# Re-placing the value projections and feed-forward matmuls around the scores in a software-pipelined local-attention network on one core

### What does this kernel compute?

```python
def attn_layer(x, Wqkv, qs, ksc, Wo):
    q, k, v = jnp.split(x @ Wqkv, 3, -1)            # 16 heads of 64
    q = l2norm(q) * qs
    k = l2norm(k) * ksc
    q = q * cos * scale + rotate_half(q) * sin * scale
    k = k * cos * inv + rotate_half(k) * sin * inv
    out = local_attention(q, k, v)                   # windows of 32, each sees itself and the one before
    return out.transpose(0, 2, 1, 3).reshape(b, n, INNER) @ Wo

def ffn_layer(x, g, bln, W1, b1, W2, b2):
    xn = (x - mu) / jnp.sqrt(var + 1e-05) * g + bln
    a, gate = jnp.split(xn @ W1 + b1, 2, -1)
    return a * jax.nn.gelu(gate, approximate=False) @ W2 + b2

for i in range(DEPTH):                               # DEPTH = 6
    x = attn_layer(shift_tokens(x), ...) + x
    x = ffn_layer(shift_tokens(x), ...) + x
```

### Which lines change?

The value projections, their copies out of PSUM, and some matmuls of the feed-forward part and output projection move to other places in the steps. On TensorE no work of the turn before (out_proj 4, centre, gate 2, outer 2) stands ahead of the scores any more in the steps with t = 1; it goes behind the values of that step or of the one before. Four value projections (0,4), (1,2), (1,4) and (0,1) run in PA at the end of the t = 1 steps; the ones that stood ahead of the scores in step 12 and at the end of steps 8, 13 and 18 are gone from there. `proj(jk, 1)` of t = 0 stands right behind the values. ScalarE makes four of the ten copies of V instead of three (VectorE six instead of seven), in other steps, and issues the three GELUs with their table loads at the end of step 12 instead of 11.

```diff
--- before.py
+++ after.py
@@ -175,8 +175,8 @@
         finished = sig("finished", JOBS)
         perm = [sig(f"perm{j}", 128) for j in range(JOBS)]
         v_done = [sig(f"v_done{i}", TIMES) for i in range(2)]
-        v_dve = [sig("v_dve0", 3), sig("v_dve1", 4)]
-        v_act = [sig("v_act0", 2), sig("v_act1", 1)]
+        v_dve = [sig(f"v_dve{i}", 3) for i in range(2)]
+        v_act = [sig(f"v_act{i}", 2) for i in range(2)]
         s_done = sig("s_done", NS)
         maxed = sig("maxed", NS)
         exps = sig("exps", NS)
@@ -202,8 +202,8 @@
         h_ready = sig("h_ready", 3)
         w2_done = sig("w2_done", 1)
 
-        V_READY = [[(v_act, 1), (v_dve, 1), (v_dve, 2), (v_act, 2), (v_dve, 3)],
-                   [(v_dve, 1), (v_dve, 2), (v_act, 1), (v_dve, 3), (v_dve, 4)]]
+        V_READY = [[(v_dve, 1), (v_act, 1), (v_dve, 2), (v_dve, 3), (v_act, 2)],
+                   [(v_dve, 1), (v_dve, 2), (v_act, 1), (v_dve, 3), (v_act, 2)]]
 
         def v_ready(half, w, turn):
 
@@ -444,13 +444,15 @@
                         square(jq, 0, tq)
                     if t == 4 and tq:
                         inverse_norm(jq, tq)
-                    if n == 8 and now:
+                    if n == 1 and now:
+                        v_copy(0, 4, PA, now)
+                    if n == 6 and now:
                         v_copy(1, 2, PA, now)
-                    if n == 13 and nxt:
-                        v_copy(0, 0, PA, nxt)
-                    if n == 18 and nxt:
-                        v_copy(0, 3, PA, nxt)
-                    if prev and n == 11:
+                    if n == 11 and now:
+                        v_copy(1, 4, PA, now)
+                    if n == 16 and nxt:
+                        v_copy(0, 1, PA, nxt)
+                    if prev and n == 12:
                         gates(prev)
 
                 nc.scalar.preload_act_table_set("natural_log_exp_and_others")
@@ -574,27 +576,19 @@
 
 
                     if t == 0 and tk:
-                        pe.wait_ge(*{0: v_ready(0, 4, tk), 5: v_ready(1, 1, tk), 10: v_ready(1, 3, tk), 15: v_ready(0, 1, tk)}[n])
+                        pe.wait_ge(*{0: v_ready(0, 3, tk), 5: v_ready(1, 1, tk), 10: v_ready(1, 3, tk), 15: v_ready(0, 0, tk)}[n])
                         proj(jk, 0, tk, PB)
-                    if n == 1 and prev:
-                        out_proj(4, prev, None)
-                    if n == 6 and prev:
-                        centre(prev)
-                    if n == 11 and prev:
-                        gate(2, prev)
-                    if n == 16 and prev:
-                        outer(2, prev)
+                    if n == 2 and now:
+                        if fresh:
+                            pe.wait_ge(*split.nth(2 * SPLIT_V[1] + 2, Turn(now.layer, 0, 1)))
+                        pe.wait_ge(*v_ready(0, 4, now))
+                        v_proj(1, 0, PA, now)
                     if n == 7 and prev:
                         if now:
-                            pe.wait_ge(*prods.nth(2 * jk + 2, tk))
+                            pe.wait_ge(*v_ready(1, 2, now))
                         variance(prev)
-                    if n in (2, 12) and now:
-                        if fresh and n == 2:
-                            pe.wait_ge(*split.nth(2 * SPLIT_V[1] + 2, Turn(now.layer, 0, 1)))
-                        pe.wait_ge(*prods.nth(2 * jk + 2, tk))
-                        v_proj(1, {2: 0, 12: 4}[n], PA, now)
                     if n == 17 and nxt:
-                        pe.wait_ge(*prods.nth(2 * jk + 2, tk))
+                        pe.wait_ge(*v_ready(0, 1, nxt))
                         v_proj(0, 2, PA, nxt)
                     if t == 3 and tq:
                         if jq or not tq.first:
@@ -602,7 +596,9 @@
                         proj(jq, 1, tq, PB)
                     if t == 4 and tq:
                         pe.wait_ge(*prods.nth(2 * jq + 2, tq))
-                        v_proj(*{4: (1, 1), 9: (1, 3), 14: (0, 1), 19: (0, 4)}[n], PB, tq)
+                        if n == 14 and new is not None:
+                            pe.wait_ge(*split.nth(2 * SPLIT_V[0] + 2, Turn(new, 0, 1)))
+                        v_proj(*{4: (1, 1), 9: (1, 3), 14: (0, 0), 19: (0, 3)}[n], PB, tq)
 
 
                     if now:
@@ -611,6 +607,9 @@
                         values(m, tm)
 
 
+                    if t == 0 and tk:
+                        pe.wait_ge(*finished.nth(jk, tk))
+                        proj(jk, 1, tk, PA)
                     if t == 1 and tk:
                         sumsq(jk, tk)
                     if t == 2 and tq:
@@ -625,45 +624,33 @@
                         if n == 7 and prev:
                             pe.wait_ge(*lnv.nth(1, prev))
                         if n == 7 and not prev:
-                            pe.wait_ge(*prods.nth(2 * jk + 2, tk))
+                            pe.wait_ge(*v_ready(1, 2, now))
                         if n == 12 and now:
                             pe.wait_ge(*v_ready(1, 4, now))
                         if n == 17:
                             pe.wait_ge(*v_ready(0, 2, nxt))
                         proj(jq, 0, tq, PA)
                     if t == 4 and tq:
-                        if n == 9:
-                            pe.wait_ge(*v_ready(1, 2, now))
-                        if n == 14:
-                            pe.wait_ge(*v_ready(0, 0, nxt))
-                        if n == 19:
-                            pe.wait_ge(*v_ready(0, 3, nxt))
                         sumsq(jq, tq)
 
 
-                    if now and n in (17, 18, 19):
-                        out_proj(n - 17, now, prev)
+                    if t == 1 and tk:
+                        pe.wait_ge(*prods.nth(2 * jk + 2, tk))
+                        v_proj(*{1: (0, 4), 6: (1, 2), 11: (1, 4), 16: (0, 1)}[n], PA, tk)
+                    if now:
+                        for p in {18: (0, 1), 19: (2,)}.get(n, ()):
+                            out_proj(p, now, prev)
                     if prev:
-                        for p in {0: (3,), 2: (5,), 3: (6, 7)}.get(n, ()):
+                        for p in {0: (3,), 1: (4,), 2: (5,), 3: (6, 7)}.get(n, ()):
                             out_proj(p, prev, None)
-                        if n in (8, 9):
+                        if n == 5:
+                            centre(prev)
+                        if n in (8, 9, 10):
                             gate(n - 8, prev)
                         if n in (12, 13, 14):
                             value(n - 12, prev)
-                        if n == 15:
-                            outer(0, prev)
-                            outer(1, prev)
-                    if t == 0 and tk:
-                        pe.wait_ge(*finished.nth(jk, tk))
-                        proj(jk, 1, tk, PA)
-                    if n == 8 and now:
-                        pe.wait_ge(*prods.nth(2 * jq + 1, tq))
-                        v_proj(1, 2, PA, now)
-                    if n in (13, 18) and nxt:
-                        if n == 13 and new is not None:
-                            pe.wait_ge(*split.nth(2 * SPLIT_V[0] + 2, Turn(new, 0, 1)))
-                        pe.wait_ge(*prods.nth(2 * jq + 1, tq))
-                        v_proj(0, {13: 0, 18: 3}[n], PA, nxt)
+                        for c in {15: (0, 1), 16: (2,)}.get(n, ()):
+                            outer(c, prev)
 
                 pe.wait_ge(*split.nth(12, Turn(0, 0, 1)))
                 turns(pe, step)
@@ -799,8 +786,6 @@
                         products(jk, 1, tk)
                     if n == 2 and now:
                         v_copy(1, 0, PA, now)
-                    if n == 12 and now:
-                        v_copy(1, 4, PA, now)
                     if n == 17 and nxt:
                         v_copy(0, 2, PA, nxt)
                     if t == 3 and tq:
@@ -818,7 +803,7 @@
                     if t == 3 and tq:
                         products(jq, 1, tq)
                     if t == 4 and tq:
-                        v_copy(*{4: (1, 1), 9: (1, 3), 14: (0, 1), 19: (0, 4)}[n], PB, tq)
+                        v_copy(*{4: (1, 1), 9: (1, 3), 14: (0, 0), 19: (0, 3)}[n], PB, tq)
                     if n == 9 and nxt:
                         shift(nxt, now)
                     if new is not None:
```

### What does the profiler show before the change?

One profiled execution on the slowest core, in us unless ns is written; L12 is line 12 of the kernel. 1 busy time (PEld: TensorE's weight loads), 2 busy tenths in 40 slices (PEclk: granted clock), 3 DMA queues, 4 the chain that ended last, 5 costly groups with the idle time before them and its releaser, 6 DMA issues. The chain is left out here.

```text
span 6508.4 us, 104407 instructions
## 1 busy us (share of the span) xinstructions
PE 5528.5 (85%) x31008; PEld 3051.2 (47%) x31008; DVE 4359.4 (67%) x6942; ACT 3728.3 (57%) x11798; POOL 2596.1 (40%) x2011
## 2 busy tenths in 40 slices
PE   6777777677777999899998999899998999899997
PEld 2333333222224555555555555555555555555553
DVE  6667666433335777777777777777777777777775
ACT  3344434223224676667666666666666666666775
POOL 1111222000003555455555555555555555555553
PEclk9888888777768999999999999999999999999998
DMA  0000000000002222222222222222222222222122
GB/s 37 0 0 0 0 0 0 20 0 0 0 0 81 49 48 49 53 54 48 48 53 50 51 47 49 53 54 47 49 48 56 51 48 48 55 53 48 46 47 65
DMA packets 160227, 244.42 MB, mean 38 GB/s; under 512 B 51280, under 2 KB 51280, under 8 KB 158928
## 3 DMA queue, kind: packets, MB, share of 16 engines
q1 hardware_dynamic: 159696, 238.08, 14.9%
HBM read 30.26 MB, written 6.29 MB: 6 GB/s over the span
## 5 line engine op out<-in xcount | busy, mean ns | idle before, releaser
L323 POOL TENSOR_TENSOR c_Pb<-c_Pb,c_rs 96x512 f32<-96x512 f32 (+1 forms) x960 | 996.9, 1038 | 1406.6 <-DVE c_rs L717 1406.6
L385 ACT ACTIVATE c_Pb<-c_S,c_nb 96x128 f32<-96x128 f32 (+1 forms) x3840 | 1344.0, 358 | 233.1 <-DVE c_nb L708 233.0
L724 DVE COPY c_PTs<-c_S 128x384 f32<-128x384 f32 (+1 forms) x960 | 558.4, 582 | 708.0 <-PE c_S L506 707.0
L396 ACT ACTIVATE c_OT<-c_PO 128x192 f32<-128x192 f32 (+1 forms) x960 | 326.5, 340 | 1072.5 <-PE c_PO L520 1072.0
L335 POOL TENSOR_TENSOR c_rot<-c_tAB 128x1024 f32<-128x1024 f32 x384 | 908.8, 2367 | 0.8 <-DVE c_tAB L687 0.8
L708 DVE TENSOR_REDUCE c_nb<-c_S 96x4 f32<-96x512 f32 (+1 forms) x960 | 656.6, 684 | 239.7 <-PE c_S L496 237.9
L329 POOL TENSOR_TENSOR c_sqs<-c_sq 128x512 f32<-128x512 f32 x384 | 487.6, 1270 | 702.5 <-ACT c_sq L363 702.5
L385 ACT ACTIVATION_READ_ACCUMULATOR c_Pb<-c_S,c_nb 96x1 f32 (+1 forms) x3840 | 756.2, 197 | 0.0
L496 PE MATMUL c_S<-c_QK 64*96 64x128 f32 (+1 forms) x7680 | 667.4, 293 | 0.0
L506 PEld LDWEIGHTS c_S<-c,c_Pb 96*128 96x128 f32 (+1 forms) x3840 | 440.7, 143 | 387.8 <-issue 232.4
L520 PE MATMUL c_PO<-c_PTs,c_V 128*64 128x96 f32 (+1 forms) x7680 | 556.5, 266 | 20.1 <-issue 19.4
(11 more groups left out here) (264 smaller groups left out, 10917.1 us busy)
## 6 DMA issues: line engine op xcount, KB each, us to landing
c_QK<-c_F SPq DMA_DIRECT2D x3072, 64.0 KB, 2.0
c_stage<-in_w_heads SPq DMA_DIRECT2D x36, 256.0 KB, 2.9
c_WT<-in_w_tails SPq DMA_DIRECT2D x6, 537.5 KB, 4.5
b_W<-in_w_level SPq DMA_DIRECT2D x1, 3133.0 KB, 10.3
a_W<-in_w_level SPq DMA_DIRECT2D x1, 3078.0 KB, 10.3
c_WT<-in_w_tails SPq DMA_DIRECT2D x6, 512.0 KB, 3.7
x<-in_x SPq DMA_DIRECT2D x1, 2048.0 KB, 7.4
x_kept<-x SPq DMA_DIRECT2D x1, 2048.0 KB, 6.3
```

Of the source, the lines that this page charges most:

```text
L323: nc.gpsimd.tensor_tensor(p, p, r, ALU.mult).then_inc(*p_ready.up())
L385: e = nc.scalar.activation(Pb[0:m, n % 3, i, :], S[0:m, 2 * (n % 2) + r, c * SPAN_K:(c + 1) * SPAN_K], ACT.Exp, bias=nb[0:m, n % 2, i:i + ...
L724: nc.vector.tensor_copy(PTs[:, n % 2].rearrange("p (b c) q -> p b c q", b=2)[:, :, :, 0:m], S[:, b:b + 2, 2 * SPAN_K:].rearrange("p b (c q ...
```

### How fast was the old version?

| what | value |
|---|---|
| time, median of 3 (lowest to highest) | 6510.61 us (6501.51 to 6510.81) |
| the profiled execution's own time | 6510.61 us |
| its span in the profile | 6508.4 us |
| TensorE busy over the span | 5528.5 us (85%) |
| VectorE / ScalarE / GpSimd busy | 67% / 57% / 40% |
| in the network, 4000 to 4500 us: TensorE busy | 451.23 of 500.00 us, granted clock 0.98 |
| the same stretch: VectorE / ScalarE / GpSimd busy | 370.16 / 337.80 / 261.67 us |
| one turn there (a second hidden-layer matmul L548 to the next turn's, 4001.84 to 4091.86) | 90.02 us |

### What was expected?

TensorE's own list was taken to set the pace. Lost cover 4.4, less 0.8 for GpSimd's sums and 0.9 for the GELUs, gave 2.7 us a turn, times 48 about 130 us: 6640 us, range 6540 to 6710.

### Did it help?

Run time went up by 5.2%.

The changed kernel takes 6844.0 us (median of 4, 6840.63 to 6852.91) against 6506.7 us (median of 4: the three runs told of above and one more): ratio 1.0521, 95% interval 1.0503 to 1.0540. It is 337 us slower, where 130 us slower was forecast, with 6710 us as the upper bound.

A forecast was written before the change was run, and what follows sets the result against it.

The forecast's parts named there:

- Lost cover: t = 1 steps and step 12: matmuls moved from under VectorE's copy cost full time, about 4.4 us a turn.
- GpSimd's sums: The moved order gives GpSimd's sum time, so its 0.4 us wait, twice a turn, goes: 0.8 us gained.
- The value projections as mere work: Step 12: a value projection about the filler's size is taken out, one of five 0.87 us costs a turn.
- The GELUs: Step 13's 1.7 us hidden-product wait shrinks; the burst's new place eats most, leaving about 0.9 us gained a turn.
- The clock, 0.98, should hold: TensorE's granted clock was expected to stay at 0.98 after the change.

### Why was the forecast right in direction and wrong in size?

**The main cause.** TensorE's list is served in order, and the change leaves it idle more often: 13.2 us a turn against 7.9 in the network. Behind the longest of these waits its clock falls as well. Three parts were separated by experiment:

- The clock. Filling the empty wait of step 14 with useless matmuls won back 99 us, as TensorE no longer fell to 1.2 GHz there.
- The handover of the PSUM bank PA. Letting VectorE instead of ScalarE copy four value projections out of it won back 77 us, or 62 us on top of the first.
- Lost cover: matmuls that ran while TensorE had to wait anyway now take their full time. With both edits 6682.5 us remain, 171 us over the kernel before measured beside it (6511.9 us), and this is mostly lost cover. Moving the fillers alone (four matmul groups that ran under a copy by VectorE) cost 140 us, and in step 12 the scores of the changed kernel wait 0.78 us where a value projection used to run, 0.78 x 48 = 37 us.

That 140 + 37 = 177 us come near 171 is not a measurement of lost cover alone: the 140 us hold a new wait for finished features, and the 171 us hold 0.4 us a turn in step 7 for VectorE's copy. By edit, the moved value projections weigh most: alone they cost 278 us, the moved fillers 140 us, and the moved GELUs alone made the kernel 36 us faster.

**Lost cover: right, with one wait missed.** The prediction said that a filler of 0.87 us runs wholly under VectorE's copy of the probabilities, that the scores can't start sooner without it, and that GpSimd's sums would no longer be waited for. The copy lets the scores start 1.15 us after the transposes without the filler; with it they started after 1.20 us. The sums are gone from the waits. The four fillers, less the sums, were put at 4 x 0.87 - 0.8 = 2.7 us a turn; moved alone they cost 140 / 48 = 2.9. About 0.8 us of this is the wait of two projections for their features (63.3 us in the stretch, against 37.3 before), which the prediction didn't have, so the two numbers agree partly by luck.

**The value projections as mere work: the step that failed.** The prediction charged them only for the cover lost in step 12, 0.87 us a turn, as if four projections in other places cost the same as before. Moved alone they cost 278 us, 5.8 us a turn. It did not follow the bank. Each of the four now ends a step with t = 1 in PA, and in three of these four places PA is wanted again right after the next transposes. ScalarE's copy stands behind the exponentials and 1.4 us of inverse norm, so the variance matmul of step 7 waits 1.6 us and the projections of steps 2 and 17 wait 0.6 us each. In the same stretch before, no matmul waited for a copy of V by ScalarE. What was needed could be read ahead: where ScalarE's list of a step with t = 1 ends, and who writes PA next. In the kernel before:

```profile
4012.21 0.69 ACT L370 ACTIVATE c_PB<-c_lnr,c 128x512 f32<-128x512 f32 x1
...
4011.12 0.48 PE L477 MATMUL c_PA<-c_WH,c_xh 128*128 128x512 f32 x1
```

The inverse norm of step 11 ends at 4012.90, while TensorE uses PA from 4011.12 on, so a copy behind it could only come late.

**The GELUs: a gain that came for another reason, and vanished.** The prediction credited 0.9 us a turn for the GELUs' new place: a shorter wait for the hidden product in step 13, most of it eaten by a longer one ahead of the projection in PB of step 14. The two waits moved that way: moved alone, the GELUs took the first from 1.7 to 1.0 us, and the second from 0.4 us in 13 turns of the stretch to 1.1 us in 36. But with the third wait nearby, ahead of the values of step 13, they add up to 72.8 us in the stretch where they were 75.2, which is no gain of this size. The 36 us (0.76 us a turn) came mainly as busy time, 5506.2 against 5528.5 us: the clock fell in steps 13 and 14 in 1 of 36 turns, against 19 of 36 before. That 0.76 lies near 0.9 is luck. Inside the change, putting the GELUs back moved the time by 6 us, within the intervals: these waits are 95.8 us in the stretch with the GELUs moved and 93.0 with them put back, and the scores of step 14 are at the lower clock in 29 or 27 of 33 turns. The value projection that ended step 13, and filled part of the wait of step 14, had moved too: with the value projections alone moved, this wait went from 5.6 us in the stretch to 34.3.

**"The clock, 0.98, should hold": it did not.** Over 2000 to 6300 us it went from 0.98 to 0.96, and the fall sits where it costs most: scores, values and sums of step 14 at 1.2 GHz in 29 of 33 turns, 2.66 us where the whole piece is slow (5.81 against 3.15 us for the same matmuls). The prediction took the mean clock of a stretch as a constant, although 0.98 was itself a mean over turns with and without a fall there, and its own sum emptied this place further. The Trainium skill says in "TensorE: Matmul & The Clock Gate", Part 1, that the array's clock is set by how busy TensorE has been recently, and names two states of it, half and full rate. This trace agrees, with 0.63 and 0.40 us for one and the same matmul form, and with the fall gone once the wait was filled.

**The sum.** 130 us were forecast and 337 measured. Clock and handover together are the 162 us that the two edits win back; the forecast had nothing for either. Without them the kernel takes 6682.5 us, where 6640 were forecast. The difference of about 42 us is as large as the credit for the GELUs, 0.9 us x 48 = 43 us, which the change does not have; this is a match of sums, and no run shows it by itself.

### What carries over to other kernels?

When a matmul moves, follow its PSUM bank as well: which engine empties it, what stands ahead of that copy in the engine's list, and who wants the bank next. A wait on an in-order engine is a place for work: here a filler of 0.87 us under a copy delayed the scores by 0.05 us, and taking four of them out cost 140 us. Ask of each wait that a change enlarges whether the clock survives it, as the work behind it may pay twice.

### What did the runs show of the hardware?

- Added work can make a kernel faster: two 128x512 float32 matmuls a turn, 1.91 us in a wait of 2.07 us, took 99 us off 6844 us. TensorE's busy time over the span fell with them, from 5618.6 to 5586.8 us, though it ran 184 instructions more.
- The clock fell here without any single long idle stretch. In steps 13 and 14 of the changed kernel TensorE was idle for 1.00 and 2.07 us with 1.5 us of work between, and the clock fell in all 33 turns. Before, with 0.43 and 1.74 us idle and 0.55 us of work between, it fell in 19 of 36. With the GELUs alone moved, 1.00 and 1.10 us idle with the work of step 13's last projection between them, it fell in 1 of 36.
- A ScalarE table load took 1.28 us in each of its places, and the GELU behind it started within 0.02 us: the square ends at 4071.15, the load starts at 4071.16, and the GELU at 4072.46. The Trainium skill gives, in "ScalarE: Activation LUTs", What ACT_TABLE_LOAD costs, 1283 ns for the load and about 1.38 us of drain beside it at every switch. This trace agrees with the load; the drain does not show in these timelines, and the measurement decides here.
